# A fused attention and expert layer: clears spread over the attention steps, maxima split on GpSimd, maxima 66 slots ahead instead of 88

## The chip, the cores and the metric

The kernel runs on one core of a Trainium2 chip. The metric is the device time of one execution in microseconds; before the change its median is 1621.56 us over 3 runs (1620.51 to 1622.86).

## What is computed

For 16 images with a text, the reference does, cut to what matters here:

```python
h = concat([x_patches @ W + b, txt])                 # 16 x 708 x 64
h = h + linear_attention(layernorm(h))               # "attention steps"
x = layernorm(h)
sx = einsum('bsh,ndh->bnsd', x, hl_w) + hl_b         # 4 heads of 16
q = einsum('bnsd,neod->bneso', sx, wq)               # 4 experts a head
k, v = sx @ wk, sx @ wv
att = softmax(q @ k * 4 + causal)                    # 708 x 708, 16 of them a batch
out = att @ v
mixed = sum over experts of out * softmax(gate(out))
f = layernorm(mixed + resid); hx = fc2(relu(fc1(f))); z = layernorm(hx + f)
h = h + z * softmax(z @ fgate)
```

The softmax takes the maximum of each row off first. The kernel gets it by a pass of its own over the scores, and adds it, as three bf16 parts, in three more rows of the product that makes the scores again for the exponentials.

## The kernel before

The program is written engine by engine; every wait is a semaphore written out by hand. It begins with attention steps (-2 to 8, two batches each), and then runs iterations it=-1 to 16. Each has 88 slots, 4 heads by 22 units; a unit is at most 512 columns of scores. Iteration `it` works on several batches at once, by flags: `C` the exponentials of batch it, `M` the maxima of batch it+1, `A` the norm and projections of batch it+2, `D1` the feed-forward part of batch it-1. For it=-2 there is only A, and its slots are laid between the attention steps (`early`, table `EARLY`). it=-1 has M and A, it=0 no D1, it=14 no A, it=15 no M, it=16 D1 alone.

Every engine walks the same slots in order, and in each slot its part of the work in the order of the code. In slot s, TensorE does the scores of unit s (`scores`, into one of two PSUM banks, L1153), the maxima's scores (`max_scores`, into one of three, L1168 and the causal mask L1171), then whatever tables of slots name: weighted sums (`PIECES`, L1191), transposes of the maxima (`turn_maxima`, L1215), sums to tokens (`to_tokens`, L1203), projections (`PROJ_AT`, L1274), VA (L1282), transposes of FX and FO (`turn`, L1221). All of the last ones use bank 7 (`MISC`) in turn: `side_bank` waits until the user before has been copied out. ScalarE does the exponentials (L643) and most copies out of that bank (NT at L657). VectorE takes the maxima (`maximum`, L824), the norms and sums. GpSimd masks the weights (L506), splits projections into bf16 parts (L541, L543), multiplies the mixture (MIXP, L560), and does the power of each norm (L576, L579).

The maxima of a half (two heads, 44 slots) go this way: VectorE joins two parts of a row (L833, `max_whole`), rounds, subtracts, rounds, subtracts (`split_maxima`, L837, L840, L843, L846, one each in five slots in a row, 44 to 48 for half 0 and 0 to 4 of the next iteration for half 1). TensorE transposes the parts (`MAX0_AT` = 56 and `MAX1_AT` = 11), ScalarE copies them to NT, and SP moves NT into three rows of QA (`max_in`) ahead of the scores of slot 0 or 44. SP's queue is in order too: each `parts_in` is 12 DMAs.

GpSimd has 13 clears to make, 8 of them at the head of its queue (`clear`, L496, MT twice and the lower rows of QA[1] among them); VectorE clears three wide ones (L1000: QA[0], KA[0], KA[1]) and then makes the attention weights (L1007 to L1024) before the first sum over H (L1054).

Of the kernel before, what the change touches and what calls it, by code (L numbers as in the profile page):

```python
# [176 lines left out]
STEPS = {step: (group, steps) for group, steps in (("max_steps", MAX_STEPS), ("norm_steps", NORM_STEPS), ("ff_steps", FF_STEPS))  # L177
# [12 lines left out]
def build(nc, a, out):  # L190
    ctx = ExitStack()
    with ctx:
# [114 lines left out]
        def schedule(eng, iteration, its=range(-1, BATCH + 1), slots=None):  # L307
# [73 lines left out]
        MAX0_AT, MAX1_AT = 56, 11  # L381
        CLEARS, WIDE_CLEARS = 13, 3
# [34 lines left out]
        def _(sp):  # L417
# [38 lines left out]
            def iteration(it, p, C, M, A, D1, prev_a, first):  # L456
                if prev_a:
                    parts_in(it + 1, 1 - p, 1, first)
                if C:
                    max_in(it, p, 1)  # L460
                if prev_a:

                    sp.wait_ge(S("cleared"), 7)
                    sp.wait_ge(S("pads"), 2 * (it + 1) + 2)
                    if not first:
                        sp.wait_ge(S("ot"), HEADS * it)
                    for e in range(EXPERTS):
# [18 lines left out]
        def _(pool):  # L486

            clears = [(XFT[0][E:P, :], 0.0), (XFT[0][E:E + 1, :], 1.0), (XFT[1][E:P, :], 0.0), (XFT[1][E:E + 1, :], 1.0), (NM[:, :, :], 0.0),
                      (MT[0][:, :, :], 1), (MT[1][:, :, :], 1), (QA[1][KDIM:P, :, :], 0.0), (OT[:, :], 1.0), (FXT[E:P, :], 0.0),
                      (FXT[E:E + 1, :], 1.0), (HXT[E:P, :], 0.0), (HXT[E:E + 1, :], 1.0)]  # L490
# [8 lines left out]
            def iteration(it, p, C, M, A, D1, prev_a, first, slots=range(SLOTS)):  # L499
                def mask(b, n, j):  # L500
# [8 lines left out]

                for slot in slots:  # L510
                    if slot == 10 and it_static(it) == -1:

                        pool.wait_ge(S("w3_in"), 16)
                        for n in range(HEADS):
                            pool.tensor_copy(GL[:, n * TILES:(n + 1) * TILES, :, EXPERTS:EXPERTS + 1].rearrange("p t g o -> p t (g o)"),
                                             GB[:, n:n + 1, :].broadcast_to((P, TILES, EXPERTS))).then_inc(S("gate_bias"), 1)
                    if A:
                        b = it + 2
                        if slot == 8:
# [7 lines left out]
                        if slot == 9 and it_static(it) == -1:  # L527
# [3 lines left out]
                        for idx, at in enumerate(PROJ_AT):  # L531
# [74 lines left out]
            clear(0, CLEARS - 5)  # L606

            for step in range(STEPS_FROM, PAIRS + 1):
                nx, back = step + 1, step - 1
                if 0 <= nx < PAIRS:  # L610
# [21 lines left out]
        def _(act):  # L632
            def iteration(it, p, C, M, A, D1, prev_a, first, slots=range(SLOTS)):
                def exponentials(slot):
# [24 lines left out]
                for slot in slots:  # L659
# [11 lines left out]
                    if A:  # L671
                        b = it + 2
                        if slot == 4:
                            done(act, "a_centred", b + 1)
                            act.activation(AS[:, :, :], AC[:, :, :], ACT.Square).then_inc(S("a_squared"), 1)
                        for c, at in enumerate(TURN_AT):
# [132 lines left out]
        def _(dve):  # L809
# [5 lines left out]
            def iteration(it, p, C, M, A, D1, prev_a, first, slots=range(SLOTS)):  # L815
                def maximum(b, slot):
# [7 lines left out]
                    dve.tensor_reduce(dst, PS[0:r, ring_bank(M_BANKS, 1 - p, slot), 0:ne * w].rearrange("p (e w) -> p e w", e=ne), AX.X, ALU.max,  # L824
                                      negate=True).then_inc(S("maxed"), 1)

                def split_maxima(b, half, step):

                    h8 = slice(half * 8, half * 8 + 8)
                    count = 2 * b + half + 1  # L830
                    if step == 0:
                        dve.wait_ge(S("maxed"), b * SLOTS + (half + 1) * SLOTS // 2)
                        stage(dve.tensor_tensor(NM[:, TILES - 2:TILES, h8], NM[:, TILES - 2:TILES, h8], NP[:, :, h8], ALU.min), "max_whole")  # L833
                    if step == 1:
                        done(dve, "max_whole", count)
                        at_least(dve, "max_psum", count - 2)
                        stage(dve.tensor_copy(NB[:, half, :, 0, :], NM[:, :, h8]), "max1")  # L837
                    if step == 2:
                        done(dve, "max1", count)
                        stage(dve.tensor_tensor(NR[:, :, :], NM[:, :, h8], NB[:, half, :, 0, :], ALU.subtract), "max_rest")  # L840
                    if step == 3:
                        done(dve, "max_rest", count)
                        stage(dve.tensor_copy(NB[:, half, :, 1, :], NR[:, :, :]), "max2")  # L843
                    if step == 4:
                        done(dve, "max2", count)
                        stage(dve.tensor_tensor(NB[:, half, :, 2, :], NR[:, :, :], NB[:, half, :, 1, :], ALU.subtract), "max3")  # L846
# [35 lines left out]
                for slot in slots:  # L882
                    if M:
                        if slot == 0:
# [11 lines left out]
                    if A:  # L896
# [17 lines left out]
                        for idx, at in enumerate(PROJ_AT):  # L914
# [7 lines left out]
                        for c, at in enumerate(PROJ_AT[:2]):  # L922
# [76 lines left out]
            for dst, value in ((QA[0][KDIM:P, :, :], 0.0), (KA[0][KDIM:P, :, :], 1.0), (KA[1][KDIM:P, :, :], 1.0)):  # L999
# [128 lines left out]
        def _(pe):  # L1128
            last_taken = [None, 0]

            def iteration(it, p, C, M, A, D1, prev_a, first, slots=range(SLOTS)):

                if slots.start == 0:
                    last_taken[:] = ["img_in_h", 2 * PAIRS] if it == -2 else ["raw", HEADS * (it - 1) + HEADS - 1]
# [89 lines left out]
                for slot in slots:  # L1224
# [25 lines left out]
                    if A:  # L1250
                        b = it + 2
                        for c, at in enumerate(TURN_AT):
# [5 lines left out]
                        if slot == RESID_AT and known_first_heads(b):  # L1258
# [6 lines left out]
                        for idx, at in enumerate(PROJ_AT):  # L1265
# [193 lines left out]
```

## Time and profile before

| what | value |
|---|---|
| median of 3 runs | 1621.56 us |
| profiled execution | 1619.91 us, span 1617.9 us |
| granted TensorE clock, mean | 0.967 |
| TensorE busy | 1408.5 us (87%) |
| VectorE busy | 1269.9 us (78%) |
| ScalarE busy | 936.3 us (58%) |
| GpSimd busy | 765.9 us (47%) |
| chain that ended last | TensorE 58%, VectorE 23%, ScalarE 8%, GpSimd 5%, issue 5% |

The span runs from the first to the last instruction; the execution's own time is 2.0 us longer. Busy shares are means over stages that have different limits, so they don't tell what an edit is worth. The chain is followed back from the last instruction, at each step to what released it.

### The profile page before, as it was taken

What the parts mean: (1) busy time and instruction counts of PE and PEld (TensorE: products, weight loads), DVE (VectorE), ACT (ScalarE), POOL (GpSimd) and SP (SyncE); (2) the same over time, 40 slices, a digit from 0 to 9 for tenths busy, and PEclk for the clock granted to TensorE, in tenths of its full rate; (3) what the DMA queues carried; (4) which work ended last, traced back from release to release, by engine and by line L of the source; (5) the groups of instructions that cost most, each with busy time, mean ns of one, the idle gap of its engine ahead of it and who ended that gap; (6) DMA issues with size and microseconds to landing.
All of it is one profiled execution on the core that took longest, in us unless ns stands there. A gap on an engine that the chain in (4) does not pass through costs nothing.

```text
span 1617.9 us, 32919 instructions
## 1 busy us (share of the span) xinstructions
PE 1408.5 (87%) x12410; PEld 820.3 (51%) x12474; DVE 1269.9 (78%) x2512; ACT 936.3 (58%) x2039; POOL 765.9 (47%) x874
## 2 busy tenths in 40 slices
PE   4997689989898989899999989898989898988752
PEld 3885345545454545455554555454545454545331
DVE  7674797788889897979898888888888889787332
ACT  2543146666666666666666666665666666665740
POOL 6343223354546454545546454545454645433543
PEclk7998799999999999999999999999999999999985
DMA  5201452323222222323232323232322222230000
GB/s 210 91 31 24 49 74 36 40 36 45 36 35 32 35 34 32 40 36 45 35 45 36 45 36 45 36 45 36 45 35 35 32 35 32 34 41 2 6 6 4
DMA packets 59638, 65.83 MB, mean 41 GB/s; under 512 B 20312, under 2 KB 58200, under 8 KB 58456
## 3 DMA queue, kind: packets, MB, share of 16 engines
q1 hardware_dynamic: 59048, 62.59, 26.4%
q8 instruction: 99, 1.62, 0.5%
q10 hardware_dynamic: 432, 1.13, 0.2%
q14 instruction: 59, 0.48, 0.1%
HBM read 13.31 MB, written 2.90 MB: 10 GB/s over the span
## 4 chain that ended last, share of the span: by engine, by line
PE 58%; DVE 23%; ACT 8%; issue 5%; POOL 5%; SPq 0%; POOLq 0%; ACTq 0%; DVEq 0%
PE PS L1191 14%; PE PS L1153 11%; PE PS L1168 9%; DVE NM L824 9%; PE PS L1203 4%; ACT PT L643 4%; POOL S L579 4%; PE PS L1221 3%; PE PS L1171 2%; PE PS L1298 2%; DVE NP L824 2%; DVE Y L958 2%; DVE OT L853 2%; PE PS L1282 1%; PE PS L1303 1%
## 5 line engine op out<-in xcount | busy, mean ns | idle before, releaser
L643 ACT ACTIVATE PT<-PS 128x392 f32<-128x392 f32 (+3 forms) x1408 | 689.5, 522 | 280.5 <-PE PS L1153 269.4
L824 DVE TENSOR_REDUCE NM<-PS 128x1 f32<-128x452 f32 (+4 forms) x1216 | 690.1, 587 | 173.0 <-PE PS L1168 106.3
L1168 PE MATMUL PS<-KA,QA 125*128 125x452 bf16 (+5 forms) x2048 | 489.5, 291 | 55.2 <-DVE NM L824 21.0
L1153 PE MATMUL PS<-QA,KA 128*128 128x392 bf16 (+3 forms) x1344 | 460.1, 345 | 60.3 <-ACT PT L643 51.9
L506 POOL TENSOR_SCALAR_AFFINE_SELECT PT<-PT 128x512 f32<-128x512 f32 (+1 forms) x384 | 247.8, 654 | 296.9 <-ACT PT L643 289.6
L1191 PE MATMUL PS<-PT,VA 128*32 128x196 f32 (+4 forms) x5120 | 304.8, 365 | 0.4 <-POOL PT L506 0.4
L1168 PEld LDWEIGHTS PS<-KA,QA 125*128 125x128 bf16 (+1 forms) x2048 | 183.6, 100 | 181.3 <-DVE NM L824 75.9
L1153 PEld LDWEIGHTS PS<-QA,KA 128*128 128x128 bf16 (+1 forms) x1408 | 143.6, 103 | 247.2 <-ACT PT L643 159.6
L1171 PE MATMUL PS<-MASKB,IDB 128*128 128x128 bf16 (+3 forms) x896 | 225.9, 252 | 0.0
L1191 PEld LDWEIGHTS PS<-PT,VA 128*32 128x32 f32 x5120 | 137.4, 109 | 150.8 <-issue 119.3
L579 POOL TENSOR_TENSOR S<-S,NEG_HALF 128x24 f32<-128x24 f32 x32 | 137.5, 4296 | 2.7
L824 DVE TENSOR_REDUCE NP<-PS 128x2 f32<-128x392 f32 (+1 forms) x192 | 113.4, 599 | 27.9 <-PE PS L1171 27.6
L1203 PEld LDWEIGHTS PS<-W3S,OT 128*128 128x128 f32 x768 | 102.5, 191 | 27.8 <-ACT NT L657 11.8
L1203 PE MATMUL PS<-W3S,OT 128*128 128x84 f32 x768 | 104.8, 273 | 8.3 <-ACT NT L657 4.7
L1171 PEld LDWEIGHTS PS<-MASKB,IDB 128*128 128x128 bf16 (+1 forms) x896 | 89.1, 99 | 32.7 <-issue 0.2
L692 ACT COPY QR<-PS 128x354 f32<-128x354 f32 x96 | 43.6, 454 | 64.7 <-PE PS L1274 64.7
L853 DVE TENSOR_TENSOR OT<-PS,MT 128x708 f32<-128x708 f32 x64 | 56.9, 889 | 15.4 <-PE PS L1191 12.8
L543 POOL TENSOR_TENSOR Q<-QR,Q 128x354 bf16<-128x354 f32 x64 | 63.5, 992 | 5.3
L541 POOL TENSOR_SCALAR Q<-QR 128x354 bf16<-128x354 f32 x64 | 39.3, 615 | 55.4 <-DVE QR L921 53.0
L576 POOL TENSOR_SCALAR S<-S 128x24 f32<-128x24 f32 x32 | 6.8, 212 | 124.1 <-DVE S L868 124.1
L570 POOL TENSOR_SCALAR FMT<-FXT 64x384 bf16<-64x384 f32 x32 | 48.0, 1500 | 28.2 <-ACT FXT L728 27.9
L560 POOL TENSOR_TENSOR MIXP<-RAW,S 128x384 f32<-128x384 f32 x64 | 52.6, 895 | 7.2 <-DVE S L955 6.1
(195 smaller groups left out, 1620.1 us busy)
## 6 DMA issues: line engine op xcount, KB each, us to landing
QA<-Q SPq DMA_DIRECT2D x192, 177.0 KB, 6.4
X<-in_x SPq DMA_DIRECT2D x8, 1176.0 KB, 7.1
KA<-K SPq DMA_DIRECT2D x128, 44.2 KB, 6.8
KA<-K2B SPq DMA_DIRECT2D x64, 44.2 KB, 6.9
MT<-MK SPq DMA_DIRECT2D x64, 44.2 KB, 4.3
out<-OUT SPq DMA_DIRECT2D x16, 160.0 KB
H<-in_txt SPq DMA_DIRECT2D x8, 256.0 KB, 7.1
QA<-NT SPq DMA_DIRECT2D x32, 33.2 KB
```

The source lines that it names most:

```text
L506: pool.affine_select(out=PT[j][0:r, :, 0:r], in_=PT[j][0:r, :, 0:r], pattern=[[0, EXPERTS], [1, r]], compare_op=ALU.is_ge, fill=0.0, base= ...
L543: pool.tensor_tensor(low, src, mid, ALU.subtract).then_inc(S("q3"), 1)
L560: pool.tensor_tensor(MIXP[:, k6, :, :].rearrange("p k d e -> p k e d"), RAW[:, n, :, 0:RAWC].rearrange("p t (e c) -> p t e c", e=EXPERTS)[ ...
L579: pool.tensor_tensor(S1[:, v + 1, :], S1[:, v, :], NEG_HALF, ALU.pow).then_inc(S(f"{name}_rstd"), 1)
L643: act.activation(PT[j][0:r, e0:e0 + ne, lo - j * P:lo - j * P + w], PS[0:r, ring_bank(S_BANKS, p, slot), 0:ne * w].rearrange("p (e w) -> p ...
L824: dve.tensor_reduce(dst, PS[0:r, ring_bank(M_BANKS, 1 - p, slot), 0:ne * w].rearrange("p (e w) -> p e w", e=ne), AX.X, ALU.max, negate=Tru ...
L853: stage(dve.tensor_tensor(OT[:, 0:SEQ], PS[:, PV_BANK:PV_BANK + 2, :].rearrange("p a w -> p (a w)")[:, 0:SEQ], MT[q][:, n, :], ALU.mult), ...
L1153: pe.matmul(PS[0:r, ring_bank(S_BANKS, p, slot), 0:ne * w], KA[p][:, n, j * P:j * P + r], QA[p][:, h0:h0 + ne, lo:lo + w], start=True, sto ...
L1168: mm = pe.matmul(bank[:, e * w:(e + 1) * w], QA[q][0:P - MROWS, n * EXPERTS + e0 + e, s0:s0 + r], KA[q][0:P - MROWS, n, lo:lo + w], start= ...
L1171: mm = pe.matmul(bank.rearrange("p (e w) -> p e w", e=ne)[:, :, w - r:w], IDB[:, 0:r], MASKB[:, 0:r].rearrange("p (e w) -> p e w", e=1).br ...
L1191: mm = pe.matmul(PS[32 * e:32 * e + 32, PV_BANK + bank, at:at + hi - lo], VA[q][0:r, j, n, :], PT[j][0:r, e, lo - j * P:hi - j * P], start ...
L1203: mm = pe.matmul(side(TILES * SELC)[:, t * SELC:(t + 1) * SELC], OT[:, t * P:(t + 1) * P], SEL[:, n, :], start=True, stop=True)
```

## The change

**Clears.** There are 15 instead of 13 on GpSimd: QA[1]'s rows are cleared in two halves as 32-bit words, and KA[1]'s rows come over from VectorE, which clears two tiles instead of three. Six stand at the head of GpSimd's queue; MT[1], the two halves of QA[1] and KA[1] follow one by one in the attention steps, each behind that step's addition to H; five stay where they were, in it=-1.

**Lead.** `maximum_of` gives slot s of iteration it the maxima of slot s + 66: batch it's last 22 in slots 0 to 21, batch it+1's first 66 in the rest. The three banks now go round without a break from batch to batch. The table of slots for A in it=-1 is pressed into slots 22 to 87 (`own_slots`). The maxima end 22 slots later, so `whole_maxima` is in slots 66 and 22, the split in slots 71 and 27 and the transposes in slots 76 and 32. The table of `early` is now worked out from the other tables and gives the same slots.

**Split.** VectorE keeps `max_whole`; the four other operations of a half go to GpSimd, one behind the other in one slot. VectorE waits for `max_rest` of the batch before ahead of a half's first maximum. On SP `max_in` of half 1 moves behind the four MT DMAs.

```diff
-        EARLY = {(3, 1): (0, 5), (4, 1): (5, 9), (5, 1): (9, 14), (6, 0): (14, 19), (6, 1): (19, 21),
-                 (7, 0): (21, 27), (7, 1): (27, 42), (8, 0): (42, 65), (8, 1): (65, SLOTS)}
...
+        def maximum_of(it, slot):
+            b, x = divmod(it * SLOTS + slot + LEAD, SLOTS)
+            return (b, x) if 0 <= b < BATCH else None
+        def maximum_bank(b, slot):
+            return M_BANKS[(b * SLOTS + slot) % len(M_BANKS)]
+        def own_slots(it):
+            late = lambda at: tuple(SLOTS - LEAD + x * LEAD // SLOTS for x in at) if it == -1 else at
...
+        LEAD = 3 * UNITS
+        WHOLE0_AT, WHOLE1_AT = 3 * SLOTS // 2 - LEAD, SLOTS - LEAD
-        MAX0_AT, MAX1_AT = 56, 11
-        CLEARS, WIDE_CLEARS = 13, 3
+        MAX0_AT, MAX1_AT = 76, 32
+        SPLIT0_AT, SPLIT1_AT = 71, 27
+        CLEARS, WIDE_CLEARS, FIRST_CLEARS = 15, 2, 6
...
-                      (MT[0][:, :, :], 1), (MT[1][:, :, :], 1), (QA[1][KDIM:P, :, :], 0.0), (OT[:, :], 1.0), (FXT[E:P, :], 0.0),
+                      (MT[0][:, :, :], 1), (MT[1][:, :, :], 1), (zero_rows(0), 0.0), (zero_rows(1), 0.0), (KA[1][KDIM:P, :, :], 1.0),
...
+                def split_maxima(b, half):
...
+                    pool.wait_ge(S("max_whole"), count)
+                    at_least(pool, "max_psum", count - 2)
+                    pool.tensor_copy(NB[:, half, :, 0, :], NM[:, :, h8]).then_inc(S("max1"), 1)
...
+                    pool.tensor_tensor(NB[:, half, :, 2, :], NR[:, :, :], NB[:, half, :, 1, :], ALU.subtract).then_inc(S("max3"), 1)
...
                 for slot in slots:
+                    if M and slot == SPLIT0_AT:
+                        split_maxima(it + 1, 0)
+                    if C and slot == SPLIT1_AT:
+                        split_maxima(it, 1)
...
-            clear(0, CLEARS - 5)
+            clear(0, FIRST_CLEARS)
...
+                    if 1 <= nx <= CLEARS - 5 - FIRST_CLEARS:
+                        pool.wait_ge(S("h_bias"), nx + 1)
+                        clear(FIRST_CLEARS + nx - 1, FIRST_CLEARS + nx)
...
-                        maximum(it + 1, slot)
-                        if SLOTS // 2 <= slot < SLOTS // 2 + 5:
-                            split_maxima(it + 1, 0, slot - SLOTS // 2)
-                    if C and slot < 5:
-                        split_maxima(it, 1, slot)
+                        maximum(*maximum_of(it, slot))
+                    if M and slot == WHOLE0_AT:
+                        whole_maxima(it + 1, 0)
+                    if C and slot == WHOLE1_AT:
+                        whole_maxima(it, 1)
...
-            for dst, value in ((QA[0][KDIM:P, :, :], 0.0), (KA[0][KDIM:P, :, :], 1.0), (KA[1][KDIM:P, :, :], 1.0)):
+            for dst, value in ((QA[0][KDIM:P, :, :], 0.0), (KA[0][KDIM:P, :, :], 1.0)):
...
-                    at_least(pe, "maxed", bank_left(M_BANKS, b, q, slot))
+                    at_least(pe, "maxed", b * SLOTS + slot - len(M_BANKS) + 1)
...
-                    done(pe, "max3", 2 * b + half + 1)
+                    pe.wait_ge(S("max3"), 2 * b + half + 1)
```

GpSimd's queue at the head of the program, from the first clears into the first attention steps (XFT, NM, MT, QA and KA are tiles to clear, XN and H those of the steps). Before:

```order
L496 MEMSET NM 128x96
L496 MEMSET MT 128x2832 x2
L496 MEMSET QA 32x11328
L613 ISA
L613 TENSOR_TENSOR XN<-XC,ST 128x2x6x64
L617 TENSOR_TENSOR H<-H,BVO 128x6x2x64
L613 TENSOR_TENSOR XN<-XC,ST 128x2x6x64
L617 TENSOR_TENSOR H<-H,BVO 128x6x2x64
L613 TENSOR_TENSOR XN<-XC,ST 128x2x6x64
```

In the change:

```order
L519 MEMSET NM 128x96
L519 MEMSET MT 128x2832
L656 ISA
L656 TENSOR_TENSOR XN<-XC,ST 128x2x6x64
L660 TENSOR_TENSOR H<-H,BVO 128x6x2x64
L656 TENSOR_TENSOR XN<-XC,ST 128x2x6x64
L660 TENSOR_TENSOR H<-H,BVO 128x6x2x64
L519 MEMSET MT 128x2832
L656 TENSOR_TENSOR XN<-XC,ST 128x2x6x64
L660 TENSOR_TENSOR H<-H,BVO 128x6x2x64
L519 MEMSET QA 32x2832
```

One MT and the QA clear leave the head; MT stands behind the second addition to H, a half of QA behind the third.

GpSimd's queue from the power of the second norm (slot 67) to the mask of slot 72 in a steady iteration, with the semaphores waited for. Before:

```order
L576 TENSOR_SCALAR S<-S 128x24 [waits ff_steps]
L579 TENSOR_TENSOR S<-S,NEG_HALF 128x24 [waits z_eps]
L541 TENSOR_SCALAR Q<-QR 128x354 [waits q_rest]
L543 TENSOR_TENSOR Q<-QR,Q 128x354 [waits q2]
L506 AFFINE_SELECT PT<-PT 128x4x128 [waits exped]
```

In the change:

```order
L619 TENSOR_SCALAR S<-S 128x24 [waits ff_steps]
L622 TENSOR_TENSOR S<-S,NEG_HALF 128x24 [waits z_eps]
L584 TENSOR_SCALAR Q<-QR 128x354 [waits q_rest]
L586 TENSOR_TENSOR Q<-QR,Q 128x354 [waits q2]
L541 CAST NB<-NM 128x6x8 [waits max_psum,max_whole]
L543 TENSOR_TENSOR NR<-NM,NB 128x48 [waits max1]
L545 CAST NB<-NR 128x6x8 [waits max_rest]
L547 TENSOR_TENSOR NB<-NR,NB 128x6x8 [waits max2]
L531 AFFINE_SELECT PT<-PT 128x4x128 [waits exped]
```

The four operations that split half 0 stand between the parts of Q (slot 68) and the mask (slot 72).

TensorE's queue in slots 75 to 77 of a steady iteration (QA and KA the scores, NB the maxima's parts, FO the last norm's result). Before:

```order
L1153 MATMUL PS<-QA,KA 128x384
L1168 MATMUL PS<-KA,QA 128x452
L1171 MATMUL PS<-MASKB,IDB 128x128
L1153 MATMUL PS<-QA,KA 128x392
L1168 MATMUL PS<-KA,QA 128x452
L1171 MATMUL PS<-MASKB,IDB 128x128
L1221 MATMUL PS<-IDENT,FO 64x128 x3
L1153 MATMUL PS<-QA,KA 128x392
L1168 MATMUL PS<-KA,QA 128x452
```

In the change:

```order
L1192 MATMUL PS<-QA,KA 128x384
L1208 MATMUL PS<-KA,QA 128x452
L1211 MATMUL PS<-MASKB,IDB 128x128
L1192 MATMUL PS<-QA,KA 128x392
L1208 MATMUL PS<-KA,QA 128x452
L1211 MATMUL PS<-MASKB,IDB 128x128
L1255 MATMUL PS<-IDB,NB 24x68
L1255 MATMUL PS<-IDB,NB 24x128 x5
L1261 MATMUL PS<-IDENT,FO 64x128 x3
L1192 MATMUL PS<-QA,KA 128x392
L1208 MATMUL PS<-KA,QA 128x452
```

Six transposes of NB now stand ahead of those of FO; both go to bank 7. They are gone from slot 56.

## Rows read from the trace of the kernel before

**Rows 1.** Windows: stretch, us, busy us (x instructions) by engine, clock, DMA share, GB/s.

```profile
168.40:225.40 57.00, 45.27 (x237) 21.46 (x235) 52.55 (x106) 11.01 (x22) 13.98 (x23) 0.86 0.44 54
...
727.10:812.50 85.40, 78.69 (x721) 44.34 (x723) 72.92 (x148) 54.66 (x120) 44.05 (x51) 1.00 0.30 38
727.10:746.50 19.40, 19.03 (x186) 11.22 (x187) 17.79 (x38) 13.82 (x31) 7.85 (x12) 1.00 0.70 91
1493.70:1509.20 15.50, 12.40 (x122) 5.73 (x120) 6.82 (x16) 11.69 (x25) 6.21 (x9) 1.00 0.06 15
```

**Rows 2.** Timeline, first 31 us: start, us, engine, line, operation [idle before].

```profile
7.23 4.98 POOL L496 MEMSET MT<- 128x2832 uint8 x2
...
7.36 2.42 DVE L1000 MEMSET KA<- 32x2832 bf16 x1 [0.54 <-issue]
...
12.26 9.54 POOL L496 MEMSET QA<- 32x11328 bf16 x1
...
13.09 8.75 DVE L1009 TENSOR_SCALAR CM<-CM 128x2 f32<-128x2 f32 x1
...
15.07 0.26 ACT L799 COPY H<-PS 68x128 f32<-68x128 f32 x1
...
23.97 0.95 DVE L1054 TENSOR_REDUCE ST<-H 128x12 f32<-128x768 f32 x1
```

**Rows 3.** Timeline of one attention step, GpSimd and VectorE.

```profile
69.86 0.18 DVE L1104 TENSOR_SCALAR PS<-PS 128x12 f32<-128x12 f32 x1 [2.09 <-PE PS L1416]
...
71.64 1.82 POOL L624 TENSOR_TENSOR H<-H,TMP 128x768 f32<-128x768 f32 x1 [4.29 <-DVE TMP L1115]
```

**Rows 4.** Timeline of VectorE, end of the iteration with maxima alone.

```profile
213.12 0.90 DVE L824 TENSOR_REDUCE NM<-PS 68x4 f32<-68x272 f32 x2
...
225.28 0.43 DVE L824 TENSOR_REDUCE NM<-PS 68x4 f32<-68x272 f32 x1
225.63 0.16 DVE L833 TENSOR_TENSOR NM<-NM,NP 128x16 f32<-128x16 f32 x1
```

**Rows 5.** DMA issues: KB each, median us from issue to landing.

```profile
MT<-MK SPq DMA_DIRECT2D x64, 44.2 KB, 4.3
```

**Rows 6.** Groups of VectorE instructions, one steady iteration: busy us, mean ns, idle before.

```profile
L921 DVE TENSOR_TENSOR QR<-QR,Q 128x354 f32<-128x354 f32 x4 | 2.1, 514 | 0.0
...
L837 DVE CAST NB<-NM 128x48 bf16<-128x48 f32 x2 | 0.9, 448 | 0.0
...
L846 DVE TENSOR_TENSOR NB<-NR,NB 128x48 bf16<-128x48 f32 x2 | 0.4, 193 | 0.0
```

**Rows 7.** Chain of waits in slot 11: start, us, what.

```profile
736.83 0.41 PE PS L1215 x6
```

**Rows 8.** Timeline around slots 27 to 34 of a steady iteration.

```profile
751.95 3.28 POOL L560 TENSOR_TENSOR MIXP<-RAW,S 128x384 f32<-128x384 f32 x4
...
757.41 1.75 DVE L958 TENSOR_REDUCE Y<-MIXP 128x384 f32<-128x1536 f32 x1
...
757.44 0.36 PE L1168 MATMUL PS<-KA,QA 125*128 125x452 bf16 x1 [0.54 <-DVE NM L824]
```

**Rows 9.** Timeline of TensorE in slots 56 and 57.

```profile
782.37 0.48 PE L1215 MATMUL PS<-IDB,NB 68*24 68x68 bf16 x6
782.78 0.39 PE L1153 MATMUL PS<-QA,KA 128*128 128x512 bf16 x1
...
783.68 0.90 PE L1203 MATMUL PS<-W3S,OT 128*128 128x84 f32 x6 [0.31 <-ACT NT L657]
```

**Rows 10.** Timeline around slot 76, GpSimd and TensorE.

```profile
794.03 0.21 POOL L576 TENSOR_SCALAR S<-S 128x24 f32<-128x24 f32 x1 [1.88 <-DVE S L868]
...
799.83 1.14 POOL L543 TENSOR_TENSOR Q<-QR,Q 128x354 bf16<-128x354 f32 x1
...
801.49 0.49 PE L1221 MATMUL PS<-IDENT,FO 128*64 128x128 f32 x3 [0.21 <-issue]
...
803.67 0.86 POOL L543 TENSOR_TENSOR Q<-QR,Q 128x354 bf16<-128x354 f32 x1
```

More of the change, by code:

```diff
@@ L176 @@
 )
-STEPS = {step: (group, steps) for group, steps in (("max_steps", MAX_STEPS), ("norm_steps", NORM_STEPS), ("ff_steps", FF_STEPS))
+STEPS = {step: (group, steps) for group, steps in (("norm_steps", NORM_STEPS), ("ff_steps", FF_STEPS))
          for step in steps}
@@ L322, in schedule, with early_slots @@
                 run(it, it % 2)
-        EARLY = {(3, 1): (0, 5), (4, 1): (5, 9), (5, 1): (9, 14), (6, 0): (14, 19), (6, 1): (19, 21),
-                 (7, 0): (21, 27), (7, 1): (27, 42), (8, 0): (42, 65), (8, 1): (65, SLOTS)}
+        def early_slots():
+            cuts = (0, A_AT[3] - 1, A_AT[5], TURN_AT[0] - 4, TURN_AT[0] + 1, TURN_AT[1] + 1, PROJ_AT[1], PROJ_AT[2] + 3, PROJ_AT[4], SLOTS)
+            places = ((3, 1), (4, 1), (5, 1), (6, 0), (6, 1), (7, 0), (7, 1), (8, 0), (8, 1))
+            return {place: cuts[n:n + 2] for n, place in enumerate(places)}
         def early(eng, iteration, step, half):
-            if (step, half) in EARLY:
-                schedule(eng, iteration, (-2,), range(*EARLY[step, half]))
+            if (step, half) in early_slots():
+                schedule(eng, iteration, (-2,), range(*early_slots()[step, half]))
         def apart(eng):
@@ L518, in iteration @@
                         b = it + 2
-                        if slot == 8:
+                        if slot == a_at[4]:
                             done(pool, "a_var", b + 1)
@@ L526, in iteration @@
                                                ).then_inc(S("a_rstd"), 1)
-                        if slot == 9 and it_static(it) == -1:
+                        if slot == a_at[4] + 1 and it_static(it) == -1:
                             pool.wait_ge(S("a_rstd"), 2)
                             clear(CLEARS - 5, CLEARS)
-                        for idx, at in enumerate(PROJ_AT):
+                        for idx, at in enumerate(proj_at):
                             if slot == at + OUT_LAG + 3:
@@ L672, in iteration @@
                         b = it + 2
[L673 removed]
+                        if slot == a_at[2]:
                             done(act, "a_centred", b + 1)
                             act.activation(AS[:, :, :], AC[:, :, :], ACT.Square).then_inc(S("a_squared"), 1)
[L676 removed]
+                        for c, at in enumerate(turn_at):
                             if slot == at + OUT_LAG:
@@ L823, in maximum, with whole_maxima @@
                     dve.wait_ge(S("max_scores"), b * SLOTS + slot + 1)
-                    dve.tensor_reduce(dst, PS[0:r, ring_bank(M_BANKS, 1 - p, slot), 0:ne * w].rearrange("p (e w) -> p e w", e=ne), AX.X, ALU.max,
+                    if slot % (SLOTS // 2) == 0:
+                        at_least(dve, "max_rest", 2 * (b - 1) + slot // (SLOTS // 2) + 1)
+                    dve.tensor_reduce(dst, PS[0:r, maximum_bank(b, slot), 0:ne * w].rearrange("p (e w) -> p e w", e=ne), AX.X, ALU.max,
                                       negate=True).then_inc(S("maxed"), 1)
-                def split_maxima(b, half, step):
+                def whole_maxima(b, half):
                     h8 = slice(half * 8, half * 8 + 8)
[L830 to L846, printed above, removed]
+                    dve.wait_ge(S("maxed"), b * SLOTS + (half + 1) * SLOTS // 2)
+                    stage(dve.tensor_tensor(NM[:, TILES - 2:TILES, h8], NM[:, TILES - 2:TILES, h8], NP[:, :, h8], ALU.min), "max_whole")
                 def sums(b, n, q):
@@ L1131, in iteration @@
             def iteration(it, p, C, M, A, D1, prev_a, first, slots=range(SLOTS)):
-                if slots.start == 0:
-                    last_taken[:] = ["img_in_h", 2 * PAIRS] if it == -2 else ["raw", HEADS * (it - 1) + HEADS - 1]
+                a_at, turn_at, resid_at, proj_at = own_slots(it)
+                if it == -2 and slots.start == 0:
+                    last_taken[:] = ["img_in_h", 2 * PAIRS]
                 def side_bank(name, count):
@@ L1257, in iteration @@
                                 turn(lambda t: AN[:, t, :], *((0, TILES // 2), (TILES // 2, TILES))[c]).then_inc(S("xft_psum"), 1)
-                        if slot == RESID_AT and known_first_heads(b):
+                        if slot == resid_at and known_first_heads(b):
                             side_bank("resid", b + 1)
```

82 lines of the change are left out of this document (48 added, 34 removed).

## Prediction

> **What bounds the kernel now.** I read the granted clock first (0.967 over the span, so it is not what limits), then the busy time by stage, then the chain of waits of one batch, then the timelines at the places that the diff touches. One profiled execution took 1619.9 us (span 1617.9 and 2.0 outside it); the three timed runs have a median of 1621.6, so a sum made on this execution may come out 1.6 low. A time counts as faster or slower here if it leaves 1621.6 by over 0.2% (3.2 us), about what a measurement can tell.
>
> The program has four stages: attention steps (to 155 us), one iteration with maxima alone (168 to 225), the iterations with exponentials, and a tail. With maxima alone VectorE is busy 52.55 of 57 us [rows 1]: it sets the pace, 57 / 88 = 0.65 us a slot. In a steady iteration (85.4 us; I read it=7 for it=1 to 13) TensorE is busy 78.69 us [rows 1], and the chain of waits runs on TensorE from slot 46 to 60, from 76 to 88 and on to slot 25 of the next batch. In slots 25 to 45 it runs on VectorE and GpSimd (OT, a mixture, a norm with its power), and TensorE waits there for maxima to be taken.
>
> **The front: clears.** A VectorE operation on 2 columns, L1009, takes 8.75 us, from 13.09 to 21.84; GpSimd's clear of QA ends at 21.80 [rows 2]. The operation is held until that clear is over. In the change QA[1]'s rows are cleared later, KA[1]'s clear leaves VectorE, and GpSimd's first clears end with one MT instead of two: 7.23 + 4.98/2 = 9.7 us. VectorE is free at 9.78, when KA[0] is cleared [rows 2], and the weights that it makes from there to L1054 took 23.97 - 12.7, less the 8.7 of being held: 2.6 us, so they end near 12.4. L1054 also needs the image rows in H, there at 15.07 + 0.26 = 15.3 [rows 2]. It starts at 15.4 instead of 23.97: **-8.6 us**, and everything up to the first transposes hangs on it. Bounds: -6 if a text or weight load turns out late, -11.5 if TensorE also loses less clock in the shorter pause before it.
>
> The skill's *Advanced Engine Details and Errata* (DVE Details) says that one of VectorE's two ports is shared with GpSimd; the trace agrees with 8.75 us for 2 columns. By that rule the four clears that move into the attention steps could each hold VectorE again.
>
> By the rows they find both engines idle: in a step GpSimd idles 4.29 us before 71.64, and VectorE 2.09 us before 69.86 [rows 3]. A clear costs about 2.49 us, half of the MT pair [rows 2], and starts when H is done, at 67.35. I cost the four at 0; without the cover they would be 4 x 2.5 = 10 us.
>
> **The fill: 66 slots ahead.** The maxima of batch 0 fill 66 slots instead of 88 before the exponentials start. The last 22 hold VectorE from 213.12 to 225.28, with two operations of 0.5 us between them that stay [rows 4]: 12.2 - 1.0 = 11.2 us go. Four of the five operations that split half 0 go to GpSimd too, 1.0 us here. The norm and projections of batch 1 are pressed into the same 66 slots; I put 0.9 us of new waiting on that. So **-11.3**. The rows of NT must now land within 12 slots, 7.8 us: transposes and copy take 1.3 [rows 9], and the nearest landing is MT's 4.3 [rows 5]. That fits; a landing of 8 would cost 1.5. Bounds -9 to -12.6.
>
> **The drain.** Iteration 15 gets the other 22 maxima into its first quarter, which takes 15.5 us now; the same quarter of a steady iteration takes 19.4 [rows 1], with VA matmuls and transposes of AN that iteration 15 does not have. Bounds 0 and 3.9 (19.4 - 15.5); I take **+1.3**, nearer to 0, since TensorE is busy only 12.40 of the 15.5.
>
> **The steady iteration, edit by edit.**
> - Four small operations a half leave VectorE, 0.19 to 0.45 us each [rows 6], 1.5 to 3.6 us a batch. They stood in slots 1 to 4 and 46 to 49, where the chain is on TensorE: gain 0. The fifth, L833, moves to slots 22 and 66; it holds VectorE 0.08 us where nothing contends [rows 4], and in slot 66 it stands ahead of the sum that GpSimd's power waits for: +0.1.
> - The transposes of half 1 move from slot 11, where they are 0.41 us of the chain [rows 7], to slot 32. There the chain is on VectorE, and TensorE waits 0.54 us for a maximum [rows 8]: -0.41 in the one place, 0 in the other. The GpSimd pieces in slot 27 push the last two MIXP operations back, to 751.95 + 3.28 + 1.2 = 756.4; the mixture on VectorE starts at 757.41 [rows 8], so 1.0 us is to spare. The mask queued behind them comes 1.2 us later for slot 34, where TensorE waits for VectorE anyway.
> - The transposes of half 0 leave slot 56. They start at 782.37, and the next user of their bank, L1203, starts at 783.68, after ScalarE's copy to NT; in between TensorE does the two score matmuls of slot 57 [rows 9]. Without them L1203 follows those two, for which I put 0.48: 1.31 - 0.48 = -0.83.
> - They come back in slot 76, just ahead of the transposes of FO, which use the same bank. Before, FO starts at 801.49, and GpSimd has finished L543 at 799.83 + 1.14 = 800.97 [rows 10]. Now four pieces follow L543 there. Nearest row for one: 0.21 us on 24 columns [rows 10], plus 0.08 between dependent operations: 4 x 0.29 = 1.16, ready at 802.2 with the semaphore. Then transposes, copy and freed bank as in slot 56, 1.31 us [rows 9]: FO starts at 803.56, **+2.07**. Behind the stalled queue stand the scores of slot 77, so ScalarE and VectorE run dry; small waits of TensorE give 0.14 back.
>
> Sum: 2.07 + 0.1 - 0.41 - 0.83 - 0.14 = +0.8 a batch, 13 batches: **+10.4**. Bounds of a piece: 0.1 below, a start-up alone, and 0.49 above, since L543 takes 1.14 with VectorE at work beside it and 0.86 without [rows 10]. So the batch lies between +0.8 - 4 x 0.11 = 0.4 and 0.8 + 4 x 0.28 = 1.9. In it=14 no L543 stands in front, the pieces are ready, and 1.31 stands against 1.24: 0. In it=0, without FO, nothing uses the bank next in slot 76: -0.5.
>
> **Sum:** -8.6 - 11.3 - 0.5 + 1.3 + 10.4 = -8.7, so 1619.9 - 8.7 = **1611**.
>
> **The rivals.**
> - *The pieces in slot 76 are ready in time* (0.27). The power or VectorE's queue gets quicker with VectorE's load lighter, TensorE finds the pieces done, 1.31 stands against 1.24, and the batch is even: -19 us, **1600** (1594 to 1605). For it: VectorE has 1.5 to 3.6 us a batch less to do. Against it: FO follows L543's end by 0.52 us [rows 10], and the pieces come after L543.
> - *Slot 76 costs double* (0.14), the other side. The pieces run beside VectorE's maxima and take 0.5 each, the mask of slot 72 queued behind them comes late for slot 78, and the batch loses 2.1 instead of 0.8: 13 x 2.1 = 27 against 19.1 gained, **1628**. It decides from the point where a batch loses 19.1 / 13 = 1.5 us.
> - *A piece costs more than VectorE's own* (0.08). L543 takes 0.86 where VectorE takes 0.51 for a subtraction of as many columns [rows 6, 10]; 0.19 for the cheapest of the small ones becomes 0.33, 0.5 more a batch: 1611 + 6 = **1617**. The skill's *GPSIMD Engine Reference* (section 4.1) speaks against this change with about 2x for two inputs. By its factor the time would be an estimated 1620.
> - *The clears hold VectorE again* (0.05) and the steps give the front's gain back: 1611 + 8.6 = **1620**.
>
> **Chances.** The forecast's own range, 1605 to 1616, has 0.46. Faster by over 0.2% (below 1618.3): forecast, first rival, a part of the third: 0.74. Slower (above 1624.8): 0.14. Within 0.2%: 0.12. The range for 8 in 10 reaches from the first rival's low end to the double cost: 1594 to 1629.
>
> **What would show it.** L1009's counterpart takes under 0.5 us, and the first sum on H starts near 15.4. The iteration with maxima alone takes about 46 us, iteration 15 about 69, a steady one 86.2. In slot 76 TensorE waits about 1 us for GpSimd's last piece and again for the copy to NT, with FO 2.6 us behind L543; the copy of slot 56 is gone from the chain. I am wrong if a steady iteration comes out under 85.4 or above 87, or if the front gains less than 6 us.

## The result and the profile after

The change takes **1643.96 us** (median of 4 runs, 1642.22 to 1644.93) beside 1622.1 for the kernel before in the same runs: ratio 1.0135, 95% interval 1.0117 to 1.0152. It is slower by 22 us, where 1611 was forecast. The profiled execution took 1642.22 us, span 1640.1, mean granted clock 0.957 (before 0.967).

The lengths below run from the first exponentials (L643 before, L691 after) of one iteration to those of the next, it=15 to the end of its last ones, in the two profiled executions:

| part | before | after | change | forecast |
|---|---|---|---|---|
| start to first maximum | 168.4 | 158.9 | -9.6 | -8.6 |
| fill, to first exponentials | 56.2 | 46.5 | -9.7 | -11.3 |
| it=0 | 74.3 | 72.6 | -1.7 | -0.5 |
| it=1 to 13 | 1112.3 | 1151.1 | +38.8 | +10.4 |
| it=14 | 83.1 | 82.7 | -0.3 | 0 |
| it=15 | 67.2 | 71.9 | +4.7 | +1.3 |
| tail | 56.5 | 56.5 | 0 | 0 |

Nearly all of the miss lies in the steady iterations and in the drain. A steady batch takes 88.6 us instead of 85.4 (before, batches of 85.4 and 85.5 take turns, and the stretch that the prediction reads as it=7 is it=6 by this count); the mean of the thirteen rises by 3.0. By quarters of 22 slots it was 20.1, 21.5, 23.7, 20.0 and is 19.6, 21.7, 22.9, 24.4: slots 11 and 56 give 0.5 and 0.8 back as forecast, and the last quarter takes 4.4 more.

The front first. Timeline of the kernel after, answering to [rows 2]:

```profile
7.23 2.46 POOL L519 MEMSET MT<- 128x2832 uint8 x1
7.36 2.42 DVE L1037 MEMSET KA<- 32x2832 bf16 x1 [0.54 <-issue]
...
10.12 0.17 DVE L1046 TENSOR_SCALAR CM<-CM 128x2 f32<-128x2 f32 x1
...
14.82 0.26 ACT L847 COPY H<-PS 68x128 f32<-68x128 f32 x1
...
15.12 0.95 DVE L1091 TENSOR_REDUCE ST<-H 128x12 f32<-128x768 f32 x1 [2.60 <-ACT H L847]
```

The operation on 2 columns takes 0.17 us where it took 8.75, and the first sum on H starts at 15.12, with the image rows, as the prediction had it.

Now slot 76 of it=7. Timeline of the kernel after from slot 67 on, GpSimd, VectorE and TensorE, answering to [rows 10]:

```profile
876.11 0.78 POOL L619 TENSOR_SCALAR S<-S 128x24 f32<-128x24 f32 x1 [1.97 <-DVE S L905]
876.31 0.52 DVE L958 TENSOR_TENSOR QR<-QR,Q 128x354 f32<-128x354 f32 x1
...
876.98 4.19 POOL L622 TENSOR_TENSOR S<-S,NEG_HALF 128x24 f32<-128x24 f32 x1
...
882.20 1.14 POOL L586 TENSOR_TENSOR Q<-QR,Q 128x354 bf16<-128x354 f32 x1
...
883.09 0.67 DVE L914 TENSOR_TENSOR FO<-YC,W3S 128x384 f32<-128x384 f32 x1
...
883.30 0.54 POOL L541 CAST NB<-NM 128x48 bf16<-128x48 f32 x1
883.92 0.28 POOL L543 TENSOR_TENSOR NR<-NM,NB 128x48 f32<-128x48 f32 x1
884.27 0.22 POOL L545 CAST NB<-NR 128x48 bf16<-128x48 f32 x1
884.57 0.28 POOL L547 TENSOR_TENSOR NB<-NR,NB 128x48 bf16<-128x48 f32 x1
...
884.95 0.47 PE L1255 MATMUL PS<-IDB,NB 68*24 68x68 bf16 x6 [1.30 <-issue]
...
885.46 0.74 ACT L705 COPY NT<-PS 24x708 bf16<-24x708 bf16 x1 [1.98 <-PE PS L1255]
...
886.34 0.49 PE L1261 MATMUL PS<-IDENT,FO 128*64 128x128 f32 x3 [0.92 <-ACT NT L705]
...
888.08 2.48 PE L1231 MATMUL PS<-PT,VA 128*32 128x512 f32 x16
```

The order is the forecast one: power, two Q parts, four pieces, transposes, copy to NT, FO. TensorE idles 1.30 us ahead of the transposes and 0.92 behind them. FO starts 3.00 us behind L586's end (882.20 + 1.14), where it stood 0.52 behind. But the last row was not foreseen. These 16 weighted sums (L1231, L1191 before) took 1.40 us before; the timeline of the kernel before has them at the same place in the batch:

```profile
802.82 1.40 PE L1191 MATMUL PS<-PT,VA 128*32 128x512 f32 x16
```

Windows of the kernel after around them (columns as in [rows 1]: the busy times, then granted clock, DMA share and GB/s):

```profile
880.00:883.70 3.70, 3.02 (x17) 1.37 (x15) 3.36 (x7) 2.87 (x7) 3.53 (x4) 1.00 0.00 0
883.70:886.90 3.20, 1.03 (x11) 0.83 (x12) 2.11 (x5) 0.78 (x2) 2.89 (x7) 1.00 0.00 0
886.90:890.30 3.40, 3.40 (x20) 0.78 (x18) 1.26 (x2) 1.43 (x3) 0.87 (x2) 0.50 0.04 12
```

TensorE was busy 1.03 of 3.20 us, and in the next 3.4 us the granted clock is 0.50: 1.2 GHz instead of 2.4, just when TensorE has work again. Such a stretch stands at this place in 12 of the 13 steady batches, and one of 6.8 us in it=15 from about slot 76 on. The one steady batch without it, it=11, takes 87.0. The kernel before has none from it=0 to it=15; its window at the same place:

```profile
803.00:806.40 3.40, 3.25 (x31) 1.81 (x23) 2.14 (x4) 1.41 (x4) 2.52 (x4) 1.00 0.00 0
```

### The profile page after: what moved, and what is told of

Its sections match the earlier page's. It is cut to its first block, busy times and chain, and to the rows that moved or that the text cites. A ratio compares the mean times of both kernels' runs of the same rounds, so it can differ in the third digit from the quotient of the medians.

```text
span 1640.1 us, 32921 instructions
## 1 busy us (share of the span) xinstructions
PE 1422.3 (87%) x12410; PEld 827.0 (50%) x12474; DVE 1230.6 (75%) x2383; ACT 936.3 (57%) x2039; POOL 807.1 (49%) x1004
## 4 chain that ended last, share of the span: by engine, by line
PE 56%; DVE 23%; POOL 9%; ACT 6%; issue 5%; DMA 1%; SPq 0%; POOLq 0%; ACTq 0%; DVEq 0%
PE PS L1231 13%; PE PS L1192 10%; PE PS L1208 9%; DVE NM L876 9%; POOL S L622 7%; PE PS L1243 4%; PE PS L1261 3%; ACT PT L691 3%; PE PS L1211 2%; PE PS L1338 2%; DVE Y L995 2%; DVE NP L876 2%; DVE YC L908 1%; PE PS L1322 1%; PE PS L1343 1%
## 5 line engine op out<-in xcount | busy, mean ns | idle before, releaser
L691 ACT ACTIVATE PT<-PS 128x392 f32<-128x392 f32 (+3 forms) x1408 | 689.7, 522 | 293.4 <-PE PS L1192 283.6
L1192 PE MATMUL PS<-QA,KA 128*128 128x392 bf16 (+3 forms) x1344 | 465.3, 348 | 56.1 <-ACT PT L691 49.0
L1231 PE MATMUL PS<-PT,VA 128*32 128x196 f32 (+4 forms) x5120 | 315.3, 374 | 0.4 <-POOL PT L531 0.4
L1231 PEld LDWEIGHTS PS<-PT,VA 128*32 128x32 f32 x5120 | 139.0, 111 | 163.7 <-issue 126.2
L622 POOL TENSOR_TENSOR S<-S,NEG_HALF 128x24 f32<-128x24 f32 x32 | 133.8, 4183 | 2.7
L890 DVE TENSOR_TENSOR OT<-PS,MT 128x708 f32<-128x708 f32 x64 | 57.3, 896 | 17.6 <-PE PS L1231 12.0
L619 POOL TENSOR_SCALAR S<-S 128x24 f32<-128x24 f32 x32 | 14.2, 445 | 109.8 <-DVE S L905 109.8
L586 POOL TENSOR_TENSOR Q<-QR,Q 128x354 bf16<-128x354 f32 x64 | 63.4, 990 | 5.3
L603 POOL TENSOR_TENSOR MIXP<-RAW,S 128x384 f32<-128x384 f32 x64 | 57.7, 953 | 8.5 <-DVE S L992 7.5
L1314 PE MATMUL PS<-XFT,WQ 128*128 128x354 f32 x128 | 51.3, 483 | 1.9 <-ACT QR L740 1.1
```

Of the source, the lines that this page charges most:

```text
L586: pool.tensor_tensor(low, src, mid, ALU.subtract).then_inc(S("q3"), 1)
L603: pool.tensor_tensor(MIXP[:, k6, :, :].rearrange("p k d e -> p k e d"), RAW[:, n, :, 0:RAWC].rearrange("p t (e c) -> p t e c", e=EXPERTS)[ ...
L622: pool.tensor_tensor(S1[:, v + 1, :], S1[:, v, :], NEG_HALF, ALU.pow).then_inc(S(f"{name}_rstd"), 1)
L691: act.activation(PT[j][0:r, e0:e0 + ne, lo - j * P:lo - j * P + w], PS[0:r, ring_bank(S_BANKS, p, slot), 0:ne * w].rearrange("p (e w) -> p ...
L890: stage(dve.tensor_tensor(OT[:, 0:SEQ], PS[:, PV_BANK:PV_BANK + 2, :].rearrange("p a w -> p (a w)")[:, 0:SEQ], MT[q][:, n, :], ALU.mult), ...
L1192: pe.matmul(PS[0:r, ring_bank(S_BANKS, p, slot), 0:ne * w], KA[p][:, n, j * P:j * P + r], QA[p][:, h0:h0 + ne, lo:lo + w], start=True, sto ...
```

## Experiments

**Theory A:** the loss comes from slot 76: the transposes wait for GpSimd's last piece, FO for the bank, and the clock falls behind these waits. **Theory B:** the lead of 66, or small operations on GpSimd, make the batch longer wherever the transposes stand. Steady batches below are it=7, from profiles; times are medians beside the kernel before on the same chip.

**Clears alone** (`e4_clears`): the kernel before with the clears of the change: 15 instead of 13 and six ahead instead of eight, KA[1] on GpSimd, and MT[1], the halves of QA[1] and KA[1] one each in the steps nx = 1 to 4.

> The kernel before with the clears of the change alone (6 ahead, 4 in the attention steps, two on VectorE). If the front is a gain of its own: first sum on H near 15.1 us, first maximum near 159 us, steady batches unchanged at 85.4, the run 1612-1614 us. If the four clears in the steps hold VectorE, or the maxima-alone iteration gives the gain back (it waits for something that was hidden): 1618-1622 us.

1611.8 us, ratio 0.995 (0.9935 to 0.9964). First sum on H at 15.62, first maximum at 159.4, batch 85.4. The front is a gain of its own. The four clears in the steps cost nothing that shows.

**GpSimd's pieces at a lead of 88** (`e5_lead88`):

```
-LEAD = 3 * UNITS; MAX0_AT, MAX1_AT = 76, 32; SPLIT0_AT, SPLIT1_AT = 71, 27
+LEAD = 4 * UNITS; MAX0_AT, MAX1_AT = 56, 11; SPLIT0_AT, SPLIT1_AT = 49, 5
```

> The change with the lead back at 88 slots: clears as in the change, the four pieces of a half on GpSimd, in slots 49 and 5, transposes in slots 56 and 11 as in the kernel before. If GpSimd's pieces cost nothing where nobody waits for them: steady batches 85.2-85.6, no stretch at 1.2 GHz in them, the run within 3 us of the kernel with the clears alone (1611.8). If small operations on GpSimd hold up VectorE or the mixture on GpSimd wherever they stand: batches 86 or more, 1620 us or more.

1612.7 us, ratio 0.9942 (0.9927 to 0.9957), batch 85.3. So GpSimd's pieces cost nothing that shows where nobody waits for them; that half of theory B falls.

**Transposes one slot later** (`e1_turn77`):

```
-MAX0_AT, MAX1_AT = 76, 32
+MAX0_AT, MAX1_AT = 77, 32
```

> The change with one number different: the transposes of half 0's maxima stand in slot 77, behind the first transposes of FO, instead of in slot 76 ahead of them. Theory A (the loss is the queue in slot 76: the transposes wait for GpSimd's last piece, FO waits for the copy to NT, and the clock falls behind these waits): FO starts within 0.7 us of GpSimd's L586, the last quarter of a steady batch falls from 24.4 to 20.5-21.0 us, no stretch at 1.2 GHz remains inside the steady batches, a batch takes 84.7-85.3, the run 1591-1600 us. Theory B (the maxima of other units beside the last quarter, 66 slots ahead, or GpSimd's pieces beside VectorE make the last quarter longer, wherever the transposes stand): the last quarter stays above 23, the run above 1630.

1603.3 us, ratio 0.9895 (0.988 to 0.991): 41 us less than the change, by one number. Its timeline in slots 74 to 78:

```profile
864.22 1.14 POOL L586 TENSOR_TENSOR Q<-QR,Q 128x354 bf16<-128x354 f32 x1
...
865.88 0.49 PE L1261 MATMUL PS<-IDENT,FO 128*64 128x128 f32 x3 [0.21 <-issue]
...
866.59 0.28 POOL L547 TENSOR_TENSOR NB<-NR,NB 128x48 bf16<-128x48 f32 x1
...
867.03 0.47 PE L1255 MATMUL PS<-IDB,NB 68*24 68x68 bf16 x6 [0.28 <-ACT FXT L781]
...
867.53 0.74 ACT L705 COPY NT<-PS 24x708 bf16<-24x708 bf16 x1 [0.26 <-PE PS L1255]
...
867.94 1.40 PE L1231 MATMUL PS<-PT,VA 128*32 128x512 f32 x16
```

FO starts 0.52 behind L586 again, the pieces are made meanwhile, the copy runs beside the weighted sums, which take 1.40. No stretch at 1.2 GHz is left in the steady batches. A batch takes 85.4, with 21.2 in the last quarter; batch, quarter and run come out a little over what A expected. The rest of theory B falls.

**Work in place of the wait** (`e2_fill`): the change with

```
 side_bank("max_sbuf", 2 * b + half + 1)
+if half == 0 and C and D1:
+    for _ in range(5):
+        pe.matmul(PS[:, MISC, 0:BANK], KA[p][:, 3, 0:P], QA[p][:, 12:16, 0:P], start=True, stop=True)
 pe.wait_ge(S("max3"), 2 * b + half + 1)
```

> The change, with five score matmuls of 512 columns more in slot 76, into the side bank that the transposes of the maxima overwrite, ahead of their wait for GpSimd: TensorE works in the 1.3 us in which it waited. They compute nothing that is used. If the clock falls because TensorE waits there: no stretch at 1.2 GHz in the steady batches, L1231 in slot 78 back from 2.4 to 1.3 us, a batch 87.0-87.2 (what it=11 takes, the one batch without the stretch), the run 1620-1626 us. If the clock falls for another reason (the wait for the copy behind it, which stays): the stretch stays, a batch 88.6 or more, the run 1642-1650 us.

1624.9 us, ratio 1.0028 (1.0019 to 1.0038). Five matmuls of no use make the change 19 us faster. Its timeline and a window:

```profile
876.22 0.47 PE L1258 MATMUL PS<-IDB,NB 68*24 68x68 bf16 x6 [0.26 <-POOL NB L547]
...
877.61 0.49 PE L1264 MATMUL PS<-IDENT,FO 128*64 128x128 f32 x3 [0.92 <-ACT NT L705]
...
878.80 1.40 PE L1231 MATMUL PS<-PT,VA 128*32 128x512 f32 x16
```

```profile
878.00:881.00 3.00, 3.00 (x26) 1.10 (x24) 1.17 (x2) 1.66 (x4) 1.00 (x2) 1.00 0.07 20
```

FO waits as before (the 0.92 stay), but the clock holds and the weighted sums take 1.40. Every batch from it=3 to 13 takes 87.0, it=15 69.7. This prices the clock: 88.6 - 87.0 = 1.6 us a batch, 1151.1 - 1132.5 = 18.6 over the thirteen, and 71.9 - 69.7 = 2.2 in it=15: 20.8 us in all. The runs differ by 19, since the matmuls stand in it=14 too, which takes 83.8 instead of 82.7, and the first exponentials start 0.6 later in this profile. They don't stand in it=15: that its stretch is gone as well is not shown to be their doing.

**The wait alone, in the kernel before** (`e10_before_wait`):

```
 side_bank("fot", 2 * b + c + 1)
+if A and C and c == 0:
+    pe.wait_ge(S("q2"), 6 * (it + 2) + 6)
 done(pe, "z_out", b + 1)
```

> The kernel before with one wait more: in slot 76 of the steady iterations TensorE waits ahead of FO until GpSimd has made the first of the last two Q parts (L541 of slot 76, ended 76.05 us into the batch; FO started at 73.95). Nothing else is changed. The wait by itself costs about 2.1-2.2 us a batch. If a wait of that length there makes the clock fall whatever stands around it: stretches of 3.4 us at 1.2 GHz in slots 76 to 79 of nearly all steady batches, L1191 in slot 78 at 2.4 instead of 1.3 us, a batch 89.0-89.4, the run 1664-1674 us. If the clock needs more than this wait (the waits of the change are two, 1.3 and 0.9 us): no stretch, a batch 87.5-87.8, the run 1646-1653 us.

1668.6 us, ratio 1.0283 (1.0269 to 1.0298). Two windows of one batch, and its weighted sums:

```profile
906.00:909.00 3.00, 1.22 (x7) 0.32 (x5) 3.00 (x6) 1.66 (x5) 2.06 (x2) 1.00 0.00 0
...
910.69:914.10 3.41, 3.41 (x21) 0.78 (x19) 1.26 (x2) 1.06 (x3) 0.61 (x2) 0.50 0.03 7
```

```profile
909.87 0.49 PE L1221 MATMUL PS<-IDENT,FO 128*64 128x128 f32 x3 [2.41 <-POOL Q L541]
...
911.36 2.59 PE L1191 MATMUL PS<-PT,VA 128*32 128x512 f32 x16
```

With no other part of the change, one wait of 2.4 us brings the stretch in 11 of the 13 steady batches. The batches without it (it=1 and 4) have 22.1 us in their last quarter, 2.1 more than before; eight have one of 3.4 us (23.5 to 23.7), three one of 6.8 (24.7).

**Pieces on VectorE, transposes still in slot 76** (`e3_pieces_dve`): all five operations of a half in slots 66 to 70 and 22 to 26 of VectorE, none on GpSimd.

> The change with all five pieces of a half on VectorE again, in slots 66 to 70 and 22 to 26; lead of 66 slots, clears and transposes in slots 76 and 32 as in the change. Theory A: the pieces are done long before slot 76, the 1.3 us of waiting ahead of the transposes goes, the 0.9 us behind them (bank of FO) stays, VectorE pays 1.2-2 us in slots 66 to 70 ahead of the sum that GpSimd's power waits for: a batch 85.5-87.0, the run 1602-1621 us. Theory B (the lead or the shared bank makes the loss, GpSimd has no part in it): a batch 88 or more, 1635 us or more.

1607.9 us, ratio 0.9925 (0.991 to 0.994), batch 85.7. The wait ahead of the transposes goes, the 0.92 behind them stays, and the clock holds in the steady batches: the 0.92 alone does not bring it down. Half 1 is better on GpSimd: the second quarter takes 22.0 here and 21.7 there.

**Pieces directly behind the power** (`e7_behind_power`):

```
-MAX0_AT, MAX1_AT = 76, 32; SPLIT0_AT, SPLIT1_AT = 71, 27
+MAX0_AT, MAX1_AT = 75, 32; SPLIT0_AT, SPLIT1_AT = 68, 27
```

> The change with GpSimd's pieces of half 0 directly behind the power, ahead of the two Q parts (slot 68 instead of 71), and the transposes in slot 75. Theory A (it is the place in GpSimd's queue): the pieces end near 72.0 us of the batch instead of 74.06, the copy to NT near 73.5, FO starts at 73.6-73.9, no stretch at 1.2 GHz, a batch 85.0-85.8, the run 1598-1609 us. If the order in the queue matters less than what GpSimd has to do in all (the same 8 operations before the mask of slot 72): FO starts after 74.5, a batch 87 or more, 1622 us or more.

1595.4 us, ratio 0.9834 (0.9816 to 0.9852), batch 84.9, a little better than expected. Timeline:

```profile
858.13 0.22 POOL L541 CAST NB<-NM 128x48 bf16<-128x48 f32 x1
...
859.27 0.50 POOL L547 TENSOR_TENSOR NB<-NR,NB 128x48 bf16<-128x48 f32 x1
...
859.87 0.47 PE L1255 MATMUL PS<-IDB,NB 68*24 68x68 bf16 x6 [0.22 <-issue]
...
861.26 0.49 PE L1261 MATMUL PS<-IDENT,FO 128*64 128x128 f32 x3 [0.40 <-ACT NT L705]
```

GpSimd does the same operations in another order, and FO's wait for the copy is 0.40. So the place in the two queues was the fault, not the work.

**Half 0 on VectorE, transposes under the power** (`e6_dve_turn71`): slots 67 to 70 of VectorE hold the four pieces of half 0, half 1 stays on GpSimd, and

```
-MAX0_AT, MAX1_AT = 76, 32
+MAX0_AT, MAX1_AT = 71, 32
```

> The change with the pieces of half 0 on VectorE, in slots 67 to 70, and its transposes in slot 71, under GpSimd's power; half 1 stays on GpSimd. If what is left of the loss in slots 76 and 77 is the bank that transposes and FO share (1.2 us a batch in the kernel with the transposes in slot 77): FO starts with z's last sum, near 73.1 us of the batch, the last quarter falls to 19.8-20.5 and a batch to 84.0-84.8, the run 1583-1596 us. If the pieces on VectorE delay the sum that the power waits for, or TensorE has no time to spare in slots 71 to 73: a batch 85.4 or more, 1603 us or more.

1591.9 us, ratio 0.9809 (0.9793 to 0.9826), batch 84.4, last quarter 20.2. Timeline:

```profile
853.20 0.23 POOL L617 TENSOR_SCALAR S<-S 128x24 f32<-128x24 f32 x1 [1.96 <-DVE S L921]
...
853.51 4.55 POOL L620 TENSOR_TENSOR S<-S,NEG_HALF 128x24 f32<-128x24 f32 x1
...
856.32 0.20 DVE L899 TENSOR_TENSOR NB<-NR,NB 128x48 bf16<-128x48 f32 x1
...
856.81 0.47 PE L1273 MATMUL PS<-IDB,NB 68*24 68x68 bf16 x6
...
857.32 0.74 ACT L703 COPY NT<-PS 24x708 bf16<-24x708 bf16 x1 [0.58 <-PE PS L1273]
...
860.75 0.49 PE L1279 MATMUL PS<-IDENT,FO 128*64 128x128 f32 x3 [0.21 <-issue]
```

Pieces and transposes end before the power does, the copy with it (858.06), and TensorE idles 0.21 us ahead of FO, as in the kernel before.

**Filling the last iteration** (`e8_fill15`, on the kernel with slot 77; `e9_both`, on the one with slot 71): six such matmuls in slot 76 of it=15 (`if C and not M and c == 0`), ahead of FO's wait.

> The kernel with the transposes in slot 77, and six score matmuls of 512 columns more into the side bank in iteration 15, slot 76, ahead of the wait for FO (1.46 us in which TensorE idles). They compute nothing that is used. If idling there makes the clock fall in the last iteration: the 3.4 us at 1.2 GHz go from slots 76 to 78, iteration 15 takes 69.6-70.0 instead of 71.1, the run 1.1-1.5 us less than 1603.3 (1601.5-1602.5). If the clock falls because the whole iteration has no maxima: the stretch only moves, iteration 15 takes 70.8 or more.

> The kernel with half 0's pieces on VectorE and its transposes in slot 71, with the six score matmuls of the last iteration added (they compute nothing that is used). That kernel's iteration 15 has 6.8 us at 1.2 GHz from 1520.1 us, before FO's wait ends, and takes 72.1. If the idling in slot 76 makes the clock fall: iteration 15 takes 69.7-70.2, the run 1589.3-1590.3. If the stretch has begun for an idle time ahead of slot 76, which the six matmuls don't fill: it stays or becomes shorter by half, iteration 15 takes 71 or more, the run 1591 or more.

In both the stretch at 1.2 GHz behind slot 76 is gone, and it=15 takes 69.7 instead of 71.1 and 72.1. Of the ten kernels without these matmuls in it=15, two have no stretch there either (the kernel before and `e2_fill`), so two runs make the cause likely and no more. The runs take 1602.5 (0.988, 0.9864 to 0.9896) and **1590.0 us (0.9797, 0.9783 to 0.981)**. Neither gain can be told in the runs' times alone, since the intervals overlap with those of the kernels without the matmuls; the length of it=15 shows it. The second is the fastest kernel here: 2% under the kernel before, 3.3% under the change.

## Why the prediction was wrong

- **Front, slots 11 and 56, it=14, tail:** right, each within 1 us; it=0 gives back 1.2 more than forecast. The bound "-11.5 if TensorE also loses less clock" was not needed.
- **Fill:** -9.7 instead of -11.3. The chain of the change has half 0's transposes (0.43 us) and copy (0.75) here, which the chain of before has not; the prediction counted VectorE alone. With the transposes in slot 75 the fill takes 44.8, with the same two rows on its chain. But two kernels that are alike up to there (`e1_turn77` and `e8_fill15`) have fills of 46.3 and 47.4, so differences of 1 us between single profiles say little, and the cause of this miss stays open.
- **The step that failed: slot 76, +2.07.** Its order of events was right; its size was not, and a cost was missing. The queue itself costs 2.8 a batch (last quarter 22.8 with the wait filled, against 20.0): FO comes 3.00 behind L586 instead of the 2.6 expected, since the four pieces take 1.55 with their gaps instead of 1.16, and L586 ends 0.4 later in the quarter than its counterpart before, since L619, ahead of the power, takes 0.78 instead of 0.21. The rest, 1.6, is the clock, for which the prediction had no term.
- **The sentence behind it:** "the granted clock first (0.967 over the span, so it is not what limits)". That is true of the kernel before, and was carried over to a kernel that makes TensorE wait where it had not. A mean clock says nothing on what a new wait does to it. The kernel with the wait filled and the wait alone show it from both sides.
- **Slot 32:** put at 0, but the second quarter takes 21.7 instead of 21.5. With the lead of 88 and half 1's transposes and pieces in slots 11 and 5 (`e5_lead88`) it takes 21.5; which part costs the 0.2 is open.
- **Drain:** +4.7 instead of +1.3. The first quarter takes 2.5 more (17.9 against 15.4), inside the bounds 0 and 3.9 but nearer to the upper one; 2.2 are the clock, whose fall in it=15 the kernel with the clears alone has as well.
- **The rivals:** *Slot 76 costs double* (0.14) had the right place and sign, and 2.1 a batch where 3.0 came; its price was built of longer pieces, of which one in four took 0.5, and it had no term for the clock either. *The pieces are ready in time* did not come: L541 starts only at the end of L586, at 883.30, and in the kernel before FO followed that end by 0.52. *A piece costs more* is true by a part: a subtraction of 48 columns takes 0.28 on GpSimd and 0.19 on VectorE [rows 6], 1.45 times. The Trainium skill's *GPSIMD Engine Reference* (section 4.1, Engine selection) has about 2 for two inputs; these rows show less. *The clears hold VectorE again* fell with the clears alone.
- **The miss in numbers:** forecast -8.7, measured +22.2 in the two profiles. Clock 20.8; the rest of the steady batches, the queue in slot 76 above all, 9.8 over 13 batches; drain without clock 1.2; fill 1.6; front, it=0 and it=14 -2.5: together 30.9.

## What to carry to other kernels

Where a change makes TensorE wait in a place where it had not, price the wait twice: once for its length, and once for the work behind it in case that runs at 1.2 GHz. Look in the windows behind each existing wait for whether the clock held there; a mean over the span doesn't show it. Work that is moved to another engine costs what stands ahead of it in that queue: put it where its inputs are ready and the engine that takes the result waits for something longer anyway, as the transposes under the power in slot 71.

## What the runs showed of the hardware

- Two waits of 1.30 and 0.92 us, 0.5 us of work between them, were followed by 3.4 us at half clock in 12 of 13 batches; one of 2.41 us by stretches of 3.4 or 6.8 us in 11 of 13; waits of 0.26 and 0.92 us, or of 0.92 alone, in none. It is no fixed price of a wait: in it=15 TensorE idles about 1.46 us ahead of FO in the kernel before without a fall, and with one in the kernel with the clears alone and in the one with slot 77. What decides between such cases is open.
- Some small operations of GpSimd take longer beside some of VectorE with two inputs in SBUF. L541 takes 0.54 beside L914, which started 0.21 ahead of it, and they end within 0.1 us of each other in all 13 steady batches; beside L890, which reads PSUM, it takes 0.22. In `e7_behind_power` L547 takes 0.50 beside L911, elsewhere 0.28. These rows look as if the hold of [rows 2] also worked the other way, on GpSimd.
- L619 takes 0.78 in the steady batches, where L958 starts 0.2 us behind its start, and they end together (876.89 and 876.83). In the kernel before, the counterpart of L958 starts 0.2 us behind L576's start too, and L576 takes 0.21 [rows 10]:

```profile
794.24 0.51 DVE L921 TENSOR_TENSOR QR<-QR,Q 128x354 f32<-128x354 f32 x1
```

  So the time between the two doesn't tell the cases apart. Over the runs it is 0.78 in all five kernels with the lead of 66 and half 0's pieces on GpSimd, and 0.21 in the four with the lead of 88; why is open.
